# Cross-attention and expert kernel: the first projection follows the outputs by three pairs instead of four

### Which function is being tuned?

```python
# x, ctx: (16, 256, 2048); 8 heads of 64; 8 experts of rank 64, two picked per row
def xattn(q, k, v):                            # q = layernorm(x), k = v = ctx
    qh, kh, vh = Wq @ q, Wk @ k, Wv @ v        # per batch, (512, 2048), split into 8 heads
    qh = softmax(qh, over the 64 channels of a head) / 8
    kh = softmax(kh, over the 2048 columns)
    context = kh @ vh.T                        # per head, 64 x 64
    out = Wo @ (context.T @ qh) + bo
    return out / norm(out, over the 256 channels) * g * 16
x = x + xattn(layernorm(x), ctx, ctx)
def ffn(h):                                    # rows of 2048; h = layernorm(x)
    w = top2(softmax(h @ gate.T)), normalised
    return sum_e w[e] * (h @ A[e].T @ B[e].T)
out = x + ffn(layernorm(x))
```

### Which lines change?

`LAG` goes from 4 to 3. Ten tiles instead of eight then stand among the output pairs (tiles 0 and 1 behind the fourth output pair instead of the fifth, and so on). Tiles 10 to 13 instead of 8 to 11 stand one behind each of the first four key pairs, and 14 and 15 instead of 12 to 15 behind the eighth. In the last body, which has no key pairs, tiles 10 to 15 are left instead of 8 to 15.

```diff
-LAG = 4
+LAG = 3
...
                 if a and f:
                     for p in range(4):
                         k_pair(a, f, p)
-                        h_tile(f, None, 8 + p)
+                        h_tile(f, None, 10 + p)
                     for p in range(4, PAIRS):
                         k_pair(a, f, p)
-                    for i in range(12, NT):
+                    for i in range(14, NT):
                         h_tile(f, None, i)
                 elif a:
                     for p in range(PAIRS):
                         k_pair(a, f, p)
                 else:
-                    for i in range(8, NT):
+                    for i in range(10, NT):
                         h_tile(f, None, i)
```

### Where does the old version spend its time?

One profiled execution on the slowest core, in us unless ns is written; L12 is line 12 of the kernel. 1 busy time (PEld: TensorE's weight loads), 2 busy tenths in 40 slices (PEclk: granted clock), 3 DMA queues, 4 the chain that ended last, 5 costly groups with the idle time before them and its releaser, 6 DMA issues.

```text
span 2267.0 us, 41412 instructions
## 1 busy us (share of the span) xinstructions
PE 2135.0 (94%) x17264; PEld 1473.3 (65%) x17264; DVE 1694.3 (75%) x2728; ACT 1003.7 (44%) x1393; POOL 1121.3 (49%) x802
## 2 busy tenths in 40 slices
PE   4689999999999999999999999999999999999996
PEld 1456667767576676667767576776757667666774
DVE  5677868778686877868778696877868687786862
ACT  5445344453544445353454534445353444535430
POOL 0074472636546264562636547264653627447263
PEclk8799999999999999999999999999999999999998
DMA  9357475775747567474765747468474856747450
GB/s 301 113 112 144 110 176 112 169 148 117 159 107 177 112 149 163 108 165 106 180 138 126 154 113 180 108 159 168 98 166 102 192 114 149 145 112 173 75 131 38
DMA packets 695691, 315.50 MB, mean 139 GB/s; under 512 B 668880, under 2 KB 669264, under 8 KB 687184
## 3 DMA queue, kind: packets, MB, share of 16 engines
q1 hardware_dynamic: 695504, 312.86, 61.2%
HBM read 111.48 MB, written 33.55 MB: 64 GB/s over the span
## 4 chain that ended last, share of the span: by engine, by line
DVE 40%; PE 40%; ACT 8%; DMA 5%; issue 4%; POOL 3%; SPq 1%; POOLq 0%; DVEq 0%; ACTq 0%
PE ps L867 10%; PE ps L868 9%; PE ps L869 9%; DVE qmx L720 6%; DVE ke L724 5%; DVE qsum L730 5%; DVE kx L585 5%; DMA kq<-kx 4%; PE ps L915 4%; PE ps L911 4%; PE ps L912 3%; DVE opnd L585 3%; ACT ke L461 3%; DVE ct_m L837 2%; ACT kx L456 1%
## 5 line engine op out<-in xcount | busy, mean ns | idle before, releaser
L355 POOL TENSOR_TENSOR ke<-ke,qrcp 128x1024 f32<-128x1024 f32 x128 | 248.4, 1941 | 450.2 <-DVE qrcp L736 450.2
L461 ACT ACTIVATE ke<-ke 128x1024 f32<-128x1024 f32 x128 | 135.3, 1057 | 465.3 <-DVE ke L724 465.3
L867 PE MATMUL ps<-kq,ct_m 128*128 128x128 f16 (+1 forms) x1536 | 313.4, 237 | 17.6 <-DMA kq<-kx 16.8
L867 PE MATMUL ps<-xh,wb 128*128 128x256 f16 x1024 | 280.2, 274 | 41.2 <-DVE x2t L741 22.1
L868 PE MATMUL ps<-kq,ct_m 128*128 128x128 f16 (+1 forms) x1536 | 313.4, 237 | 0.0
L869 PE MATMUL ps<-kq,ct_m 128*128 128x128 f16 (+1 forms) x1536 | 312.6, 237 | 0.0
L867 PE MATMUL ps<-ct_m,kq 128*128 128x256 f16 x1024 | 278.9, 272 | 2.7 <-DVE ke L767 2.6
L869 PE MATMUL ps<-xh,wb 128*128 128x256 f16 x1024 | 279.8, 273 | 0.0
L868 PE MATMUL ps<-xh,wb 128*128 128x256 f16 x1024 | 279.8, 273 | 0.0
L869 PE MATMUL ps<-ct_m,kq 128*128 128x256 f16 x1024 | 279.0, 273 | 0.0
L868 PE MATMUL ps<-ct_m,kq 128*128 128x256 f16 x1024 | 279.0, 272 | 0.0
(11 more groups left out here) (153 smaller groups left out, 5375.5 us busy)
## 6 DMA issues: line engine op xcount, KB each, us to landing
stage<-in_x SPq DMA_DIRECT2D x32, 1024.0 KB, 5.9
x2t<-in_xt SPq DMA_DIRECT2D x64, 512.0 KB, 4.8
out<-x2t SPq DMA_DIRECT2D x64, 512.0 KB, 5.3
stage<-in_ctx SPq DMA_DIRECT2D x30, 1024.0 KB, 6.8
wb<-in_aT SPq DMA_DIRECT2D x1, 4096.0 KB, 17.4
x2t<-in_bT SPq DMA_DIRECT2D x2, 2048.0 KB, 15.5
kq<-kx SPq DMA_TRANSPOSE x256, 4.4
stage<-in_ctx SPq DMA_DIRECT2D x3, 512.0 KB, 6.2
```

Source lines behind the costliest of these rows:

```text
L355: nc.gpsimd.tensor_tensor(e, e, r, ALU.mult).then_inc(q_nrm, 1)
L461: nc.scalar.activation(two, two, ACT.Exp, scale=1.0 / (S_Z * S_W)).then_inc(q_exp, 1)
L867: nc.tensor.matmul(acc, l_hi, r_hi, start=first, stop=False)
```

### How fast was the old version?

| | |
|---|---|
| median of three runs | 2269.0 us (2268.45 to 2269.13) |
| the profiled execution's own time | 2268.77 us |
| span of the profile | 2267.0 us |
| PE (TensorE matmul) busy | 2135.0 us, 94% |
| DVE (VectorE) busy | 1694.3 us, 75% |
| ACT (ScalarE) busy | 1003.7 us, 44% |
| POOL (GpSimd) busy | 1121.3 us, 49% |
| chain that ended last, by engine | DVE 40%, PE 40%, ACT 8%, DMA 5%, issue 4%, POOL 3% |
| granted TensorE clock, mean | 0.985 |

### What happened to the run time?

New time over old: 1.0195, so slower.

The changed kernel took 2313.29 us (2310.1 to 2314.09, four runs) against 2268.72 us: 44.6 us more, ratio 1.0195, 95% interval 1.0177 to 1.0213. The profiled execution took 2314.04 us, its span is 2312.3 us.

What follows compares the result with a forecast made beforehand. TensorE was taken to bound each round up to the fifth key pair, ScalarE and VectorE after it. Two more tiles in front cost 2.79 us in fifteen rounds, 42 us: 2269.0 + 42 = 2311; predicted 2310 us, range 2300 to 2318.

Steps and rivals of the forecast that it cites:

- The price of the tiles: Among the output pairs: two tiles cost 2.79 us, 5.41 us for a pair with two tiles against 2.62 alone.
- It hardly costs: Among the outputs: starting tiles one output pair earlier hardly costs, though it gives nothing back.
- The just-in-time step: At the first tile: it would start at 1241.2, its input being split by 1241.0; later tiles have more time.
- The count of fifteen: Over the loop: fifteen rounds have both a projection and key pairs, each 2.79 us later.
- The sum of 42 us: Whole kernel: 15 x 2.79 = 42 us added to 2269.0, giving 2311.
- The rule behind the sum: Up to the fifth key pair's end: fourteen tiles instead of twelve delay its copy and the chain behind by 2.79 us.
- The strongest way to the other side: Behind the fifth key pair: TensorE holds the stretch, savings cancel costs, time stays 2269 us; within 0.2% given 0.06.
- TensorE has room: Behind the eighth key pair: the two tiles removed free 2.8 us of TensorE, but the chain does not pass there.

### Why was the prediction right, and where its steps were not?

The forecast was 2310 us (2300 to 2318), slower at 0.91. Measured were 2313.3 us against 2268.7.

**The main cause.** The change puts two tiles of the projection, 2.79 us of TensorE, in front of the first key pair, where every round waits for TensorE, and takes them from behind the eighth, where TensorE had room. The third output's squares to the first key copy grew from 26.85 to 29.65 us, a round from 134.82 to 137.60, and from the fifth key copy to the query maximum nothing changed (35.5 and 35.4 us). Where the tiles had stood, TensorE now waits 1.8 us for the last key copy. With the lag left at four and two tiles pulled forward behind the first two key pairs instead, the kernel took 2310.1 us with rounds of 137.61: the same cost without the shorter lag.

**The price of the tiles held.** It was read as 5.41 us for an output pair with two tiles less 2.62 for one without, and the middle round grew by 2.78.

**"It hardly costs" to start the tiles one output pair earlier held in the middle rounds only.** There the first tile follows its output pair without a wait (split done at 1264.7, matmul at 1264.8). In the first round it waits 1.8 us for its split. The just-in-time step was read from one middle round and not from the first.

**The count of fifteen left out the last round.** The loop has seventeen turns and not the sixteen that the forecast names: one with outputs and no tiles among its key pairs, fifteen with both, and one that only ends the expert part. The last turn's tiles behind the outputs have no key pairs to delay, and the forecast took them for free. But the very last output pair comes two tiles later too, and the sums of squares on GpSimd begin only behind it: TensorE's wait for them grew from 9.6 to 12.4 us. The sum of 42 us compares with 45.3 in the traces, divided by a mark that stands once a round (the reciprocal root of the first normalisation, on GpSimd): 4.72 up to the mark of the second round, 37.98 over the next fourteen rounds (2.71 each), 2.6 behind the last. The first of these holds two tiles and the first tile's wait (2.79 and 1.8); about 0.3 of difference lies ahead of the first tile, where the first output's squares start at 150.01 and 150.31. That rounds give 2.71 and not 2.79 on average comes from a few long rounds in either kernel (136.1 and 135.9 us before, 138.4 and 139.0 after); what makes those long was not tried.

**The rule behind the sum was wrong, though its number was right.** The forecast counted the tiles ahead of the end of the fifth key pair: fourteen where there were twelve. With lag three but twelve tiles there again (one behind each of the first two key pairs, four behind the eighth) the kernel took 2301.6 us, where the count says 2273. With lag four and the tiles of the third and fourth key pair put behind the eighth, so that ten stand ahead of the end of the fifth key pair, it took 2265.1, where the count says 2227. What the forecast missed is a second chain beside TensorE's: from the second key copy through exponential, halves and maximum on ScalarE and VectorE to the second exponential, 11.94 us, only 0.94 shorter than TensorE's way with its three tiles (12.88). The three tiles behind the second, third and fourth key pair are hidden in it but for 0.94 us, tiles ahead of the second key pair are not. With the same two tiles moved from behind the first two pairs to behind the third and fourth, all counts equal, the kernel went from 2301.6 to 2286.4 us. The change itself puts its tiles ahead of both chains and leaves those among the key pairs where they were, and so, by luck, the wrong rule gave the right sum.

**The strongest way to the other side** was that TensorE held the stretch behind the fifth key pair, so that what was lost in front would come back behind. It did not: the stretch kept its length. But the room there was smaller than "TensorE has room" suggests: with six tiles behind the eighth pair instead of four the chain ran through them in eleven of fifteen rounds, and most rounds took 134.7 us or more where 133.9 was to be had.

### What carries over to other kernels?

Work moved on a busy engine costs what the stretch it enters charges, less what the stretch it leaves returns; read both from one round, and look for the next chain that takes over before counting on a return. A chain that is last by 0.94 us hands back 0.94 us, however much is taken out of it. A forecast from a middle round has to be walked through the first and the last round too, where waits differ.

### What did the runs show of the hardware?

PE busy rose by 16.9 us with the same 17264 matmuls. In nine of the fifteen rounds the granted clock falls after the new hole in front of the context products: over the 12.1 us from their start it is 0.86 or 0.87. In the other six, and in all fifteen rounds of the kernel before, it is 1.00 there. Stretches around that hole, one round early and one late, kernel after (columns: us, busy us of PE, PEld, DVE, ACT, POOL, granted clock, DMA share, GB/s):

```profile
486.00:496.00 10.00, 8.26 (x52) 5.15 (x51) 7.17 (x6) 5.42 (x5) 0.00 (x0) 0.87 0.90 151
1313.00:1323.00 10.00, 8.25 (x58) 5.14 (x57) 6.78 (x7) 6.54 (x6) 0.00 (x0) 1.00 0.84 131
```

The early one in pieces, the hole first:

```profile
491.30:493.00 1.70, 0.00 (x0) 0.00 (x0) 0.43 (x1) 1.67 (x2) 0.00 (x0) 1.00 0.36 68
494.00:496.00 2.00, 2.00 (x11) 1.45 (x10) 2.00 (x3) 0.00 (x0) 0.00 (x0) 0.50 1.36 162
498.00:500.00 2.00, 2.00 (x21) 1.80 (x19) 1.18 (x2) 1.97 (x3) 0.70 (x1) 1.00 0.36 68
```

A clock of 0.50 is 1.2 GHz and one of 1.00 is 2.4; 0.87 is a stretch partly at the one and mostly at the other. TensorE was at full clock and busy up to the hole of 1.70 us, and at 0.50 behind it. The hole in the late round is nearly the same (10.00 less 8.25 us), yet there the clock stays; why is open. The drop cost nothing measurable: from the mark at 498.08 or 1463.77, right behind a drop, to the next mark it took 137.61 and 137.55 us, from those at 1188.59 and 1326.17, with a full clock, 137.58 and 137.60. The chain that ended last runs in all fifteen rounds through the mark on GpSimd and not through the context products.

By the Trainium skill, page "Perfetto Trace Analysis", section "Identifying the Most-Contended Engine", the busy share of matmuls is no good measure of how near TensorE is to its peak; the traces agree, as busy PE went up by 16.9 us with no matmul added.

VectorE's and GpSimd's operations lengthen each other here: a low half of 128x2048 took 2.29 us with GpSimd idle, 2.64 in the kernel before, where it began inside a square on GpSimd, and 2.93 in the kernel with lag three and tiles 10 and 11 behind the third and fourth key pair, where it began 0.49 us into an addition of 1.27 us on GpSimd; the square behind it then took 2.97 us where others of its form take 1.04. The Trainium skill, page "SBUF — State Buffer", section "Who interferes with whom", describes the port pair that the two share as an exclusive lock, not a split of bandwidth. The trace agrees in kind: the later operation is stretched by about what the earlier has left (the addition had 0.78 us left, 1286.03 less 1285.25, and the low half took 0.64 more, 2.93 less 2.29; the low half then had 2.07 us left, 1288.18 less 1286.11, and the square took 1.93 more, 2.97 less 1.04).
